# Twenty-two blocks of the last stage taken through their first norm inside the edge-message stage

## The chip, the cores and the metric

The kernel runs on 1 core of a Trainium2 chip. The time is the device time of one execution in microseconds (us), the median of a few runs. The engines are TensorE (PE in the profile, PEld for its weight loads), VectorE (DVE), ScalarE (ACT), GpSimd (POOL) and the DMA queues, which SyncE (SP), ACT and POOL issue to.

## The reference, cut to what matters

There are N = 100000 nodes with 256 features and E = 25000 edges, sorted by `dst`; everything is float32.

```python
def reference(x, src, dst, edge_weight, ...):
    agg = segment_sum(x[src], dst, N)                 # first graph layer
    z = (1 + eps) * x + agg
    t = relu(batchnorm(z @ W1 + b1, g1, bt1))         # 256 -> 512, statistics over all nodes
    u = t @ W2 + b2 + x                               # 512 -> 256
    x1 = layernorm(x + relu(batchnorm(u, g2, bt2)))   # the "first norm", per row
    support = x1 @ LW.T                               # second graph layer
    agg2 = segment_sum(edge_weight[:, None] * support[dst], src, N)
    return layernorm(x1 + agg2)                       # the "second norm", per row
```

The second layer needs `x1` only for the rows that `dst` names, so the kernel computes these rows by themselves for its messages, and `x1` of all nodes later.

## The kernel before, in words

The program is a chain of blocks (`nc.Block()`); within one, each engine has its own instruction list, ordered by semaphores, and at its end all engines meet.

1. Edge stage of the first layer (0 to about 900 us): gathers of `x[src]`, sums by `dst`, adds into the table `agg` in DRAM.
2. Gram stage (about 900 to 1350 us): statistics of the first batchnorm.
3. Convolution stage (to 3596.6 us): 195 blocks of 512 rows and a short one; writes `u` to `ubuf` and x at the `dst` rows to `xdst`, zeroes the table `agg2` (198 writes of 1 MB by SP, L640), and sums u and its square on POOL. At its end PE adds these sums over partitions (L726), and DVE makes scale and shift of the second batchnorm (L836 to L851). SP's list ends with a wait until all zeroes have landed.
4. Message stage (to 4322.6 us): 98 groups `g` of 256 edges. Per group SP loads 256 KB of x (`rx`, L940) and POOL gathers 2 x 128 rows of u (`ru`, L959). DVE scales, shifts, applies relu, adds x and takes row statistics (L1042 to L1073, `group`); ACT takes the square root (L1100) and makes the messages (`msg`, L1107); PE merges edges of one node by a selection matrix and turns the result in one product (`pturn`, L1167); ACT copies it out (`turned`, L1114); PE multiplies by LW (`comb`, L1177); ACT copies to `sums` (L1120); POOL adds 2 x 128 rows into `agg2` by indirect DMA (L968). A row may occur in two groups, so each add waits until the one before it has landed (`m_added`). `ru`, `rx`, `msg`, `sums` have ERING = 4 buffers. POOL's order in the loop is gather of g + 2, add of g - 4. In the last 36 groups SP also loads blocks 0 to 5 of u and x for the next stage, one pair of 1 MB transfers after every sixth group (L948, L949).
5. Last stage (to 5392.4 us): 98 blocks of 1024 rows (97 and one of 84 partitions), EBUF = 6 buffers each for `un` (u), `xn` (x, then x1) and `an` (agg2, then the result). For each block: PE turns u (L1254), ACT applies batchnorm and relu (`relu`, L1289), PE turns back (L1265), DVE adds x (`add_x`, L1397) and takes row statistics (`stats`, L1402), ACT and DVE form the inverse deviation (L1297, L1298, L1366 to L1384), ACT scales (`scaled`, L1314): this is x1. The second half: DVE adds agg2 (L1414) and takes statistics, ACT forms the result (`result`, L1303) and issues the store (L1309). ACT's list per step is relu of half 0 of b + 1, store of b - 4, scaled of b - 1, deviation, relu of half 1, result of b - 3, deviation of b - 2. Loads of u and x are issued by SP, of agg2 by POOL.

Of the kernel before, what the change touches and what calls it, by code (L numbers as in the profile page):

```python
# [13 lines left out]
K = 2  # L14
# [5 lines left out]
EBUF = 6  # L20
KA = 4
# [72 lines left out]
def gnn(nc, x, src, dst, ew, W1, b1, g1, bt1, W2, b2, g2, bt2, eps_gin, LW, out):  # L94
# [12 lines left out]
    with whole:  # L107
# [472 lines left out]

        ph = ExitStack()
# [10 lines left out]
        usum = sb("usum", [128, G, D], f32, ph)  # L592
        qsum = sb("qsum", [128, G, D], f32, ph)
        st2 = sb("st2", [128, 4, D], f32, ph)
# [28 lines left out]
        with ph, nc.Block() as block:  # L623
# [47 lines left out]
            def _(pe):  # L671
# [51 lines left out]
                pe.wait_ge(s2, 1)  # L723
                for j, t in enumerate((usum, qsum)):
                    for g in range(G):
                        last = nc.tensor.matmul(pt[j][:, 0:D], ones[:, :], t[:, g, :], start=(g == 0), stop=(g == G - 1))  # L726
                last.then_inc(p2, 1)
                pe.wait_ge(s2, 15)
                for j, t in enumerate((scale2, bias2)):
                    for h in range(KD):  # L730
                        last = nc.tensor.transpose(pt[2 + j][:, h * 128:(h + 1) * 128], t[:, h * 128:(h + 1) * 128], ident[:, :])
                last.then_inc(p2, 1)

            @block.scalar
            def _(act):
# [38 lines left out]
                act.wait_ge(s2, 6)  # L774
                nc.scalar.activation(st2[:, 3, :], st2[:, 2, :], ACT.Sqrt).then_inc(p2, 1)

            @block.vector
            def _(dve):
# [49 lines left out]

                n = [1]

                def mark(ins):
                    n[0] += 1
                    ins.then_inc(s2, 1)
                    dve.wait_ge(s2, n[0])
                dve.wait_ge(p2, 1)
                mark(nc.vector.tensor_scalar(st2[:, 0, :], pt[0][:, 0:D], 1.0 / N, None, ALU.mult))  # L836
                mark(nc.vector.tensor_scalar(st2[:, 1, :], pt[1][:, 0:D], 1.0 / N, None, ALU.mult))
                mark(nc.vector.tensor_tensor(st2[:, 2, :], st2[:, 0, :], st2[:, 0, :], ALU.mult))
                mark(nc.vector.tensor_tensor(st2[:, 2, :], st2[:, 1, :], st2[:, 2, :], ALU.subtract))
                mark(nc.vector.tensor_scalar(st2[:, 2, :], st2[:, 2, :], 0.0, EPS, ALU.max, ALU.add))  # L840
                mark(nc.vector.tensor_tensor(st2[:, 0, :], st2[:, 0, :], rows2[:, 0, :], ALU.add))
                dve.wait_ge(p2, 2)
                mark(nc.vector.reciprocal(st2[:, 1, :], st2[:, 3, :]))
                refine(mark, st2[:, 1, :], st2[:, 2, :], st2[:, 3, :])
                mark(nc.vector.tensor_tensor(scale2[:, :], st2[:, 1, :], rows2[:, 1, :], ALU.mult))
                mark(nc.vector.tensor_tensor(st2[:, 2, :], rows2[:, 0, :], st2[:, 0, :], ALU.subtract))
                mark(nc.vector.tensor_tensor(st2[:, 2, :], st2[:, 2, :], scale2[:, :], ALU.mult))
                mark(nc.vector.tensor_tensor(bias2[:, :], st2[:, 2, :], rows2[:, 2, :], ALU.add))
                dve.wait_ge(p2, 3)
                for j in range(2):  # L850
                    mark(nc.vector.tensor_copy(cols2[:, j * KD:(j + 1) * KD],  # L851
                                               pt[2 + j][:, 0:KD * 128].rearrange("p (h c) -> p h c", c=128)[:, :, 0]))

            @block.gpsimd
            def _(pool):
# [31 lines left out]
                pool.sem_inc(s2, 1)  # L887
# [7 lines left out]
        ph = ExitStack()  # L895
        rx = [sb(f"rx{s}", [128, K, D], f32, ph) for s in range(ERING)]
        ru = [sb(f"ru{s}", [128, K, D], f32, ph) for s in range(ERING)]
# [4 lines left out]
        mcnt = [sb(f"mcnt{s}", [128, K], f32, ph) for s in range(ERING)]  # L902
        diag = [sb(f"mdiag{s}", [128, K, 128], f32, ph) for s in range(2)]
        target = [sb(f"mtarget{s}", [128, K], i32, ph) for s in range(ERING)]
        stat = sb("mstat", [128, K, 6], f32, ph)
        mv = sb("mmv", [128, K, 2], f32, ph)
        mrs = sb("mrs", [128, 4, K], f32, ph)
        keyrow = [ps(f"mkeyrow{s}", 512, ph) for s in range(2)]
        pturn = [ps(f"pturn{s}", KD * K * 128, ph) for s in range(2)]
        comb = [ps(f"mcomb{s}", K * D, ph) for s in range(2)]  # L910

        mx_loaded = [sem(f"mx_loaded{s}") for s in range(ERING)]
        mu_gathered = [sem(f"mu_gathered{s}") for s in range(ERING)]
        m_picked = sem("m_picked")
# [18 lines left out]
        m_added = sem("m_added")  # L933

        with ph, nc.Block() as block:
            @block.sync
            def _(sp):
                def load(g, slot, use):
                    after(sp, m_msg, g - ERING + 1)
                    sp.dma_start(rx[slot][:, :, :].rearrange("p k d -> p (k d)"),  # L940
                                 xdst[bass.ds(g, 1)].rearrange("a p r -> (a p) r")).then_inc(mx_loaded[slot], 16)

                first = max(0, NG - 6 * EBUF)
                over(sp, 0, first, ERING, load)
                for s in range(EBUF):
                    for g in range(first + 6 * s, min(first + 6 * s + 6, NG)):
                        load(g, g % ERING, g // ERING)
                    sp.dma_start(un[s][:, :, :].rearrange("p g d -> p (g d)"), block_of(uve, s, 128)).then_inc(un_loaded[s], 16)  # L948
                    sp.dma_start(xn[s][:, :, :].rearrange("p g d -> p (g d)"), block_of(xve, s, 128)).then_inc(xn_loaded[s], 16)  # L949
                for g in range(first + 6 * EBUF, NG):  # L950
                    load(g, g % ERING, g // ERING)

            @block.gpsimd
            def _(pool):
                def gather(g, slot, use):
                    pool.wait_ge(m_picked, g + 1)
                    pool.sem_inc(pool_passed, 1)
                    for k in range(K):
                        pool.indirect_dma_start(ru[slot][:, k, :], None, ubuf,  # L959
                                                IOA(ap=picked[slot][:, k:k + 1], axis=0)).then_inc(mu_gathered[slot], 16)  # L960

                def add(g, slot, use):
                    pool.wait_ge(m_sums, g + 1)
                    pool.wait_ge(m_target, g + 1)
                    after(pool, m_added, g * (16 * K))
                    pool.sem_inc(pool_passed, 1)
                    for k in range(K):
                        pool.indirect_dma_start(agg2, IOA(ap=target[slot][:, k:k + 1], axis=0), sums[slot][:, k, :], None,  # L968
                                                compute_op=ALU.add).then_inc(m_added, 16)

                def both(g, slot, use):
                    gather(g + 2, *back(slot, use, -2))
                    add(g - 4, slot, use - 1)

                for g in range(6):
                    gather(g, g % ERING, g // ERING)
                over(pool, 4, NG - 2, ERING, both)
                for g in range(NG - 6, NG):
                    add(g, g % ERING, g // ERING)
                pool.wait_ge(m_added, NG * 16 * K)  # L980

            @block.vector
            def _(dve):
                sc = scale2[:, :].unsqueeze(1).to_broadcast([128, K, D])
                bi = bias2[:, :].unsqueeze(1).to_broadcast([128, K, D])

                def pick(g, slot):
                    after(dve, m_y, g - ERING + 1)
                    nc.vector.tensor_copy(picked[slot][:, :], gdst[:, group_columns(g)]).then_inc(m_picked, 1)

                def scales(g):
# [22 lines left out]
                    def weigh():  # L1014
                        dve.wait_ge(m_small, g * 5 + 4)
                        nc.vector.tensor_tensor(r, r, wgt[:, group_columns(g)], ALU.mult).then_inc(m_small, 1)
# [7 lines left out]
                def choose(g, slot):  # L1024
                    dve.wait_ge(m_sel, g + 1)
                    nc.vector.scalar_tensor_tensor(out=mcnt[slot][:, :], in0=mcnt[slot][:, :], scalar=2.0,
                                                   in1=sdiff[:, group_columns(g)], op0=ALU.min, op1=ALU.mult).then_inc(m_aim, 1)

                def aim(g, slot, use):
                    after(dve, m_added, (g - ERING + 1) * (16 * K))  # L1030
                    dve.wait_ge(m_aim, g + 1)
                    nc.vector.tensor_tensor(target[slot][:, :], mcnt[slot][:, :], sbase[:, group_columns(g)],
                                            ALU.add).then_inc(m_target, 1)

                def group(g, slot, use, small, picks=True, aims=True):


# [3 lines left out]
                    dve.wait_ge(mu_gathered[slot], (use + 1) * (16 * K))  # L1041
                    nc.vector.tensor_tensor(ru[slot][:, :, :], ru[slot][:, :, :], sc, ALU.mult).then_inc(m_a, 1)  # L1042
# [3 lines left out]
                    nc.vector.tensor_tensor(ru[slot][:, :, :], ru[slot][:, :, :], bi, ALU.add).then_inc(m_b, 1)  # L1046
                    between()
                    if picks:
# [415 lines left out]
```

## Time and profile before

| | us |
|---|---|
| median of 3 runs (lowest, highest) | 5395.79 (5395.79, 5397.48) |
| the profiled execution's own time | 5394.05 |
| its span, first to last instruction | 5392.4 |
| busy in the span: PE, DVE, ACT, POOL | 4017.2, 3813.5, 3023.6, 2561.7 |
| mean granted TensorE clock | 0.861 |

All times below are from the profiled execution, counted from the start of its span. "Busy" is time in which an instruction of the engine runs; instructions that issue a DMA from SP or ACT are not counted. The share of DMA is the mean busy share of the 16 DMA engines. What a wait cost is read from the instruction that stood behind it.

### The profile page before, as it was taken

To read this page: it belongs to the slowest core of one execution; us is meant where nothing else is said; L and a number is where in the kernel's file an instruction comes from. 1 tells how busy PE (TensorE), PEld (TensorE's weight loads), DVE (VectorE), ACT (ScalarE), POOL (GpSimd) and SP (SyncE) were. 2 spreads that over 40 slices of the span, in tenths; PEclk is the share of its full clock that TensorE was granted. 3 is DMA by queue.
4 is the path that set the end of the run, shared out by engine and by line. 5 is a ranking of instruction groups with operands and counts; after the bars stand their busy time and mean duration, and the time that the engine had idled before them with its cause. 6 is when DMAs were issued, how large, how long until landed. Compare 5 with 4: busy or idle time off the path is not lost. (4 is left out here: it accounts for less than half of the span.)

```text
span 5392.4 us, 86631 instructions
## 1 busy us (share of the span) xinstructions
PE 4017.2 (74%) x26830; PEld 2983.3 (55%) x26830; DVE 3813.5 (71%) x6389; ACT 3023.6 (56%) x5247; POOL 2561.7 (48%) x1586
## 2 busy tenths in 40 slices
PE   8133327887999999999999999976776555555553
PEld 6122224444677777777777777755665454555553
DVE  4111108998677777777777777766665489999998
ACT  1000003443566666666666666644443389999999
POOL 7167770000566666666666666658877600000000
PEclk9666669999999999999999999988778767677776
DMA  9955559997455555555555555545566579999997
GB/s 397 426 131 86 85 75 368 410 410 303 172 210 210 210 208 208 208 208 208 208 209 209 209 208 208 207 172 114 116 127 153 114 307 395 396 394 395 396 394 270
DMA packets 342604, 1312.22 MB, mean 243 GB/s; under 512 B 46066, under 2 KB 98034, under 8 KB 267194
## 3 DMA queue, kind: packets, MB, share of 16 engines
q1 hardware_dynamic: 198358, 873.99, 42.6%
q0 software_dynamic: 98752, 230.92, 18.1%
q10 hardware_dynamic: 45428, 206.53, 9.4%
q8 instruction: 30, 0.49, 0.0%
q14 instruction: 36, 0.29, 0.0%
HBM read 821.77 MB, written 489.49 MB: 243 GB/s over the span
## 5 line engine op out<-in xcount | busy, mean ns | idle before, releaser
L792 DVE TENSOR_TENSOR tl<-tf,th 128x512 f16<-128x512 f32 (+1 forms) x784 | 1054.9, 1401 | 266.7 <-ACT th L745 266.7
L863 POOL TENSOR_TENSOR usum<-usum,ub 128x1024 f32<-128x1024 f32 x196 | 643.9, 3285 | 667.8 <-DVE ub L805 667.7
L705 PE MATMUL pc<-w2h,th 128*128 128x256 f16 x3136 | 855.4, 273 | 1.4 <-DVE ub L805 1.4
L707 PE MATMUL pc<-w2h,tl 128*128 128x256 f16 x3136 | 855.4, 273 | 0.0
L706 PE MATMUL pc<-w2l,th 128*128 128x256 f16 x3136 | 855.3, 273 | 0.0
L757 ACT ACTIVATE sq<-ub 128x1024 f32<-128x1024 f32 x196 | 207.2, 1057 | 779.0 <-DVE ub L805 779.0
L1265 PE MATMUL wr<-ident,wt 128*128 128x128 f32 x1568 | 317.6, 369 | 437.8 <-ACT wt L1289 437.8
L742 ACT ACTIVATE tf<-pt,bias,scale 128x512 f32<-128x512 f32 (+1 forms) x784 | 612.1, 781 | 9.5 <-PE pt L695 9.5
L745 ACT ACTIVATE th<-pt,bias,scale 128x512 f16<-128x512 f32 (+1 forms) x784 | 616.1, 786 | 0.0
L396 PE MATMUL comb<-rows_x,sel 128*128 128x256 f32 x980 | 269.9, 440 | 456.1 <-DMA rows_x<-in_x,gsrc 300.3
L866 POOL TENSOR_TENSOR qsum<-qsum,sq 128x1024 f32<-128x1024 f32 x196 | 548.9, 2800 | 0.0
L1265 PEld LDWEIGHTS wr<-ident,wt 128*128 128x128 f32 x1568 | 250.6, 189 | 499.5 <-ACT wt L1289 499.3
L1229 POOL DMA_DIRECT2D an<-agg x98 | 51.8, 529 | 974.5 <-DMA out_dram<-an 965.0
L396 PEld LDWEIGHTS comb<-rows_x,sel 128*128 128x128 f32 x980 | 218.8, 226 | 524.4 <-DMA rows_x<-in_x,gsrc 318.1
L695 PE MATMUL pt<-zh,w1h 128*128 128x512 f16 x1568 | 467.3, 380 | 5.4 <-issue 3.0
L547 PE MATMUL pg<-zz 128*128 128x512 f16 (+1 forms) x1568 | 396.6, 353 | 98.4 <-DVE zz L471 98.4
L695 PE MATMUL pt<-zl,w1h 128*128 128x512 f16 x1568 | 467.1, 380 | 0.0
L695 PE MATMUL pt<-zh,w1l 128*128 128x512 f16 x1568 | 466.8, 379 | 0.0
L251 ACT COPY sums<-comb 128x1024 f32<-128x1024 f32 x49 | 49.6, 1012 | 721.7 <-PE comb L396 444.7
L327 DVE TENSOR_TENSOR diag<-ident,kdst 128x512 f32<-128x512 f32 x49 | 34.1, 695 | 574.3 <-PE keyrow L387 574.2
L286 POOL DMA_INDIRECT agg<-sums,tdst x196 | 308.9, 1576 | 231.9 <-issue 213.6
L1303 ACT ACTIVATE an<-an,ers 128x256 f32<-128x256 f32 (+1 forms) x784 | 397.1, 601 | 6.8 <-DVE ers L1384 6.7
(181 smaller groups left out, 9732.8 us busy)
## 6 DMA issues: line engine op xcount, KB each, us to landing
agg<-zrows SPq DMA_DIRECT2D x198, 1024.0 KB, 9.7
xb<-in_x SPq DMA_DIRECT2D x195, 512.0 KB, 9.5
ab<-agg SPq DMA_DIRECT2D x195, 512.0 KB, 8.8
xc<-in_x SPq DMA_DIRECT2D x195, 512.0 KB, 4.6
ac<-agg SPq DMA_DIRECT2D x195, 512.0 KB, 5.6
ubuf<-ub ACTq DMA_DIRECT2D x195, 512.0 KB, 4.7
un<-ubuf SPq DMA_DIRECT2D x97, 1024.0 KB, 9.1
xn<-in_x SPq DMA_DIRECT2D x97, 1024.0 KB, 7.3
```

The costliest lines, as they stand in the source:

```text
L396: last = nc.tensor.matmul(comb[g % 2][:, k * D:(k + 1) * D], sel[g % ASEL][j][:, k * 128:(k + 1) * 128], rows_x[g % AROWS][:, j, :], start ...
L695: last = nc.tensor.matmul(pt[m][:, 0:n], w, mv, start=(j == 0), stop=(j == len(terms) - 1))
L705: nc.tensor.matmul(o, th[s][:, k, c], w2h[:, k, :], start=(k == 0), stop=False)
L706: nc.tensor.matmul(o, th[s][:, k, c], w2l[:, k, :], start=False, stop=False)
L707: last = nc.tensor.matmul(o, tl[s][:, k, c], w2h[:, k, :], start=False, stop=(k == KH - 1))
L742: nc.scalar.activation(tf[:, m, 0:n], pt[m][:, 0:n], ACT.Relu, bias=bias1[:, m:m + 1], scale=scale1[:, m:m + 1])
L745: nc.scalar.activation(th[b2][:, m, 0:n], pt[m][:, 0:n], ACT.Relu, bias=bias1[:, m:m + 1], scale=scale1[:, m:m + 1]).then_inc(relu_done, 1)
L792: nc.vector.tensor_tensor(tl[s][:, m, 0:n], tf[:, m, 0:n], th[s][:, m, 0:n], ALU.subtract).then_inc(tl_ready, 1)
L863: nc.gpsimd.tensor_tensor(usum[0:P], usum[0:P], ub[s][0:P], ALU.add).then_inc(usum_done, 1)
L866: nc.gpsimd.tensor_tensor(qsum[0:P], qsum[0:P], sq[0:P], ALU.add).then_inc(u_summed, 1)
L1265: last = nc.tensor.transpose(wr[half][0:P, g * D + h * 128:g * D + (h + 1) * 128], wt[half][:, h, g * P:(g + 1) * P], ident[:, :])
L1303: last = nc.scalar.activation(an[s][0:P, g, :], an[s][0:P, g, :], ACT.Identity, bias=ers[0:P, 1, s % 2, 2, g:g + 1], scale=ers[0:P, 1, s % ...
```

## The change

**Order and data.** NX = 22 full blocks get x1 within the message stage ("early" blocks, in numbers 0 to 21). Blocks 0 to 15 are written to DRAM, into the table `agg`, whose contents are no longer needed. Blocks 16 to 21 stay in the six `xn` buffers. The last stage runs through a list `order`: first the six kept blocks, then the 76 others with the 16 stored ones spread among them. An early block is in the second half only.

```diff
+NX = 22
+EPART = 4
+URING = 6
...
+        KEPT = min(NX, EBUF)
+        NSTORED = NX - KEPT
+        order, early_next, full_next = [(NSTORED + i, None) for i in range(KEPT)], 0, NX
+        others = NE + 1 - KEPT
+        for i in range(others):
+            if (i * NSTORED + others // 2) % others >= others - NSTORED:
+                order.append((early_next, None))
...
+            else:
+                order.append((full_next, full_next - NX))
```

**SP in the message stage.** Eight quarters (two blocks) of u and x are loaded before the first group, then one quarter of u and one of x per group; in the last 25 groups also quarters of u for the first six full blocks.

```diff
+                for e in range(2):
+                    for q in range(EPART):
+                        load_early(e, q)
+                first = NG - EPART * EBUF - 1
+                for g in range(NG):
+                    load(g)
+                    load_early(g // 4 + 2, g % 4)
+                    if 0 <= g - first < EPART * EBUF:
+                        preload((g - first) // EPART, (g - first) % EPART)
```

A quarter is two of the eight rows of each of 128 partitions: 2 KB per partition, 256 KB.

**POOL.** Six `ru` buffers; the indices are read from `gdst` and `tsrc` and no longer copied, so DVE's copy L989 and the waits on it go.

```diff
+                for g in range(URING):
+                    gather(g)
+                for g in range(NG):
+                    add(g)
+                    if g + URING < NG:
+                        gather(g + URING)
```

**DVE** per group, behind the group's own work (and every fourth group the four small steps of the inverse deviation, `early_inverse`):

```diff
+                    nc.vector.tensor_tensor(y, fwr[:, :], y, ALU.add).then_inc(f_y, 1)
...
+                    last = nc.vector.bn_stats(fest[:, e % 2, q, :],
+                                              xn[e % EBUF][:, 2 * q:2 * q + 2, :].rearrange("p g d -> p d g"))
...
+                for g in range(NG):
+                    group(g, scales(g - 1) if g else [])
...
+                    if 0 < g <= 4 * NX:
+                        early_y(g - 1)
+                        if late:
+                            late.pop(0)()
+                        early_stats(g - 1)
```

**ACT** per group: first its instructions of before (turn of g - 2, message of g - 1, deviation of g, spread of g + 2, evacuate of g - 3), then `early_relu` (2 activations of 128x256), `early_store` (256 KB, blocks 0 to 15) and `early_scaled` (2 activations of 128x256):

```diff
+                for g in range(NG + 3):
...
+                    if g < 4 * NX:
+                        early_relu(g)
+                    if g >= 5 and (g - 5) % 4 == 0 and (g - 5) // 4 < NX:
+                        early_deviation((g - 5) // 4)
+                    if g >= 11:
+                        early_store((g - 11) // 4, (g - 11) % 4)
+                    if g >= 7 and (g - 7) // 4 < NX:
+                        early_scaled((g - 7) // 4, (g - 7) % 4)
```

**PE** per group: turn(g - 2), spread(g + 1), combine(g - 3), then `early_turn(g)` and `early_back(g - 1)`, four transposes each. The turning product of a group is merged: for each half and each j one matmul over (j + 1) * 128 columns, which makes 4 matmuls of what were 6, of the same number of columns.

```diff
-                        for k in range(K):
-                            for j in range(k, K):
-                                o = h * K * 128 + k * 128
-                                last = nc.tensor.matmul(pturn[slot % 2][:, o:o + 128], msg[slot][:, j, h * 128:(h + 1) * 128],
-                                                        sel[slot][j][:, k * 128:(k + 1) * 128], start=(j == k), stop=(j == K - 1))
+                        o = h * K * 128
+                        for j in reversed(range(K)):
+                            last = nc.tensor.matmul(pturn[g % 2][:, o:o + (j + 1) * 128], msg[slot][:, j, h * 128:(h + 1) * 128],
+                                                    sel[slot][j][:, :], start=(j == K - 1), stop=(j == 0), skip_group_check=True)
```

**Statistics of the second batchnorm.** The sums over partitions (L726) and the chain L836 to L851 move from the end of the convolution stage to the head of the message stage, behind the meeting of all engines and in front of group 0. SP's wait for the zeroes stays at the end of the convolution stage.

**Last stage.** Same operations, walking `order`:

```diff
+                for i in range(EBUF, NE + 1):
+                    b, f = order[i]
+                    if f is not None and f >= EBUF:
+                        sp.wait_ge(e_ut, (f - EBUF + 1) * 2)
+                        load_u(sp, b, NX + f)
+                    sp.wait_ge(e_v, (i - EBUF + 1) * 2)
+                    load_x(sp, b, held(i), xve if f is not None else x1v)
```

The loops of both stages, which before ran in hardware loops of 4 or 6 steps, are written out in full.

## Rows read from the trace of the kernel before

**Rows 1.** Stretches: length, busy us of each engine (instructions), TensorE clock, DMA share, GB/s.
```profile
3624.10:4270.40 646.30, 443.63 (x2051) 380.82 (x2051) 399.46 (x1847) 274.61 (x649) 506.12 (x365) 0.81 0.61 130
4270.40:4322.60 52.20, 10.82 (x52) 9.26 (x51) 5.54 (x27) 6.62 (x13) 22.30 (x14) 0.64 0.32 38
4322.60:4400.00 77.40, 49.34 (x269) 45.90 (x270) 63.20 (x119) 60.46 (x132) 4.31 (x8) 0.68 0.73 284
4400.00:5320.00 920.00, 526.71 (x2773) 470.27 (x2771) 889.86 (x1825) 919.96 (x2083) 45.89 (x87) 0.71 1.00 395
5320.00:5392.40 72.40, 17.40 (x96) 15.09 (x96) 53.25 (x116) 60.38 (x139) 1.61 (x3) 0.59 0.44 170
```

**Rows 2.** Order of time, last stage, one step of ACT and DVE: start, length, instruction.
```profile
4699.90 3.31 ACT L1314 ACTIVATE xn<-xn,ers 128x256 f32<-128x256 f32 x8
4704.94 4.05 ACT L1303 ACTIVATE an<-an,ers 128x256 f32<-128x256 f32 x8
4710.60 3.31 ACT L1314 ACTIVATE xn<-xn,ers 128x256 f32<-128x256 f32 x8
```

**Rows 3.** Groups of instructions, last stage, 4500 to 5000 us: count, busy us, mean ns, idle before.
```profile
L1402 DVE BATCH_NORM_STATS2 est<-xn 128x6 f32<-128x512 f32 x188 | 128.5, 697 | 1.6
L1397 DVE TENSOR_TENSOR xn<-wr,xn 128x1024 f32<-128x1024 f32 x94 | 113.8, 1210 | 14.9 <-PE wr L1265 14.8
```

**Rows 4.** Stretch of the gram stage, which only loads; columns as in rows 1.
```profile
1000.00:1200.00 200.00, 161.76 (x1879) 96.88 (x1878) 189.13 (x158) 81.60 (x79) 0.00 (x0) 1.00 1.03 410
```

**Rows 5.** Order of time, message stage: POOL through one burst; SP's pair of loads.
```profile
4073.81 1.62 POOL L968 DMA_INDIRECT agg<-msums,mtarget  x1 [0.56 <-issue]
4075.73 1.60 POOL L968 DMA_INDIRECT agg<-msums,mtarget  x1 [0.30 <-issue]
...
4084.60 1.62 POOL L968 DMA_INDIRECT agg<-msums,mtarget  x1 [4.33 <-DMA agg<-msums,mtarget]
...
4074.32 0.44 SPq L948 DMA_DIRECT2D un<-ubuf  x1
```

**Rows 6.** Waits of POOL, message stage: in total, times, longest.
```profile
POOL agg L968 <- DMA agg<-msums,mtarget: 24.3, 6, 4.3
```

**Rows 7.** Order of time: two of the last adds, nothing beside them; the next stage's first loads.
```profile
4303.66 1.55 POOL L968 DMA_INDIRECT agg<-msums,mtarget  x1 [3.08 <-DMA agg<-msums,mtarget]
4310.09 1.55 POOL L968 DMA_INDIRECT agg<-msums,mtarget  x1 [3.01 <-DMA agg<-msums,mtarget]
```

**Rows 8.** Groups of instructions, message stage, 3700 to 4000 us; columns as in rows 3.
```profile
L968 POOL DMA_INDIRECT agg<-msums,mtarget x88 | 144.2, 1638 | 29.4 <-issue 25.1 <-ACT msums L1120 4.3
L959 POOL DMA_INDIRECT ru<-ubuf,picked x88 | 100.4, 1141 | 26.8 <-issue 26.8
L1042 DVE TENSOR_TENSOR ru<-ru,scale 128x512 f32<-128x512 f32 x44 | 30.5, 693 | 94.4 <-DMA ru<-ubuf,picked 94.4
```

**Rows 9.** The same stretch, 3700 to 4000 us; columns as in rows 1.
```profile
3700.00:4000.00 300.00, 210.15 (x962) 183.85 (x963) 190.68 (x883) 130.65 (x308) 244.09 (x176) 0.77 0.59 115
```

**Rows 10.** Head of the message stage: DMA up to 3597; statistics; first group; first add.
```profile
3592.00:3594.00 2.00, 0.00 (x0) 0.00 (x0) 1.86 (x5) 0.00 (x0) 0.00 (x0) 0.50 1.02 422
3594.00:3597.00 3.00, 1.11 (x4) 0.71 (x4) 1.24 (x5) 0.00 (x0) 0.00 (x0) 0.50 0.14 60
...
3582.04 3.45 PE L726 MATMUL pt<-usum,ones 128*128 128x256 f32 x8 [6.08 <-POOLq L887]
3596.26 0.35 DVE L851 COPY cols<-pt 128x2 f32<-128x2 f32 x2 [1.27 <-PE pt L731]
3603.09 0.69 DVE L1042 TENSOR_TENSOR ru<-ru,scale 128x512 f32<-128x512 f32 x1 [5.63 <-DMA ru<-ubuf,picked]
3624.10 2.05 POOL L968 DMA_INDIRECT agg<-msums,mtarget  x1 [1.70 <-ACT msums L1120]
```

**Rows 11.** PE in order of time: eight transposes at the full and at the half clock.
```profile
4327.84 1.04 PE L1265 MATMUL wr<-ident,wt 128*128 128x128 f32 x8
4336.82 1.91 PE L1265 MATMUL wr<-ident,wt 128*128 128x128 f32 x8
```

More of the change, by code:

```diff
@@ L937, in _, with load @@
             def _(sp):
-                def load(g, slot, use):
+                def load(g):
                     after(sp, m_msg, g - ERING + 1)
[L940 to L949, printed above, removed]
@@ L967, in add @@
                     for k in range(K):
-                        pool.indirect_dma_start(agg2, IOA(ap=target[slot][:, k:k + 1], axis=0), sums[slot][:, k, :], None,
+                        c = g * K + k
+                        pool.indirect_dma_start(agg2, IOA(ap=tsrc[:, c:c + 1], axis=0), sums[g % ERING][:, k, :], None,
                                                 compute_op=ALU.add).then_inc(m_added, 16)
[L971 to L979, printed above, removed]
+                for g in range(URING):
[4 more added lines that the diff above has]
+                        gather(g + URING)
                 pool.wait_ge(m_added, NG * 16 * K)
@@ new lines, in scaled @@
+                def scaled(i):
+                    if not 0 <= i <= NE or order[i][1] is None:
+                        return
+                    b, f = order[i]
+                    s, P = held(i) % EBUF, rows_of(b)
+                    act.wait_ge(e_c[0], f * 4 + 4)
+                    for g in range(EG):
+                        last = nc.scalar.activation(xn[s][0:P, g, :], xn[s][0:P, g, :], ACT.Identity,
+                                                    scale=ers[0:P, 0, f % 2, 0, g:g + 1])
+                    last.then_inc(e_x1, 1)
@@ L1349, in _ @@
+                relu(0, 0)
+                relu(0, 1)
+                for i in range(NE + 5):
+                    relu(i + 1, 0)
+                    store(i - 4)
+                    scaled(i - 1)
+                    deviation(i, 0)
+                    relu(i + 1, 1)
+                    result(i - 3)
+                    deviation(i - 2, 1)
                 for s in range(EBUF):
@@ L1432, in _ @@
-                sweep(dve, step)
-                for small in inverse(NE, 0, NE, TE):
-                    small()
-                second_half(NE - 1, (NE - 1) % EBUF, (NE - 1) // EBUF, 128, inverse(NE - 2, 1, NE - 2, 128))
-                second_half(NE, NE % EBUF, NE // EBUF, TE, inverse(NE - 1, 1, NE - 1, 128))
-                for small in inverse(NE, 1, NE, TE):
+                    dve.wait_ge(e_v, i * 2 + 2)
+                    stats(1, i, an[s], P, small)
+                for i in range(NE + 3):
+                    small = inverse(i - 1, 0)
+                    if i <= NE and order[i][1] is not None:
+                        b, f = order[i]
+                        add_x(i, 0)
+                        between(small)
+                        add_x(i, 1)
+                        dve.wait_ge(e_y, f * 2 + 2)
+                        stats(0, f, xn[held(i) % EBUF], rows_of(b), small)
+                    for late in small:
+                        late()
+                    late = inverse(i - 3, 1)
+                    second_half(i - 2, late)
+                    for small in late:
+                        small()
@@ L1438, in _ @@
+                for small in inverse(NE, 1):
                     small()
```

588 lines of the change are left out of this document (326 added, 262 removed).

## The prediction

> **What bounds the kernel now.** I read the page's 40 slices first (which engine is full in which stage), then one table of stretches for the two stages that the change touches, then the order of time in each, then the waits.
>
> *Last stage* [rows 1]. From 4400 to 5320 us ACT is busy 919.96 of 920 us, the DMA engines' share is 1.00 at 395 GB/s, and DVE is busy 889.86. Three resources are full together. One step takes 10.70 us (scaled begins at 4699.90 and again at 4710.60) [rows 2]. A block moves 4 transfers of 1 MiB, 4.19 MB, which at 395 GB/s is 10.6 us. So whatever one resource is relieved of, the next stands right behind it; this decides what the change can give here.
>
> *Message stage* [rows 1]. POOL is busy 506 of 646 us, the others less. But rows 8 show that each of POOL's four indirect DMAs per group has some 0.3 us of "issue" before it, which brings POOL to full: 2 x (1.638 + 1.141) + 4 x 0.31 = 6.8 us per group. From the first add at 3624.10 to 4270.4 there are 91 periods of 646.3 us; POOL waited 24.3 us in six long stalls, where it would have stood 0.3 each [rows 6], so a period without them is (646.3 - 24.3 + 1.8) / 91 = 6.85 us. The six stalls are the six pairs of 1 MB loads: the pair is issued at 4074.32, the add of 4073.81 is followed by the next only at 4084.60, 10.79 us later [rows 5]. A second chain is nearly as long: an add waits until the one before has landed, and with nothing beside it that takes 6.43 us (4303.66 to 4310.09) [rows 7]. So the slack behind POOL's own 6.85 us is 0.4 us.
>
> **The change part by part**, against the span of 5392.4 us; the execution took 1.65 us more, and its 5394.05 is 1.7 below the median shown.
>
> *1. Last stage, what it moves.* Before, of 98 x 4 MiB transfers 12 were loaded ahead: 380 x 1.0486 = 398.5 MB. After: 76 full blocks x 4, less 6 u loads ahead, 298; 16 stored blocks x 3 (x1, agg2, out), 48; 6 kept x 2, 12; 358 transfers, 375.4 MB. At 395 GB/s: 1008.8 us before, 950.4 after, 58.4 less. The stage took 1069.8 us (4322.6 to 5392.4), so ramp and drain cost 61 us: in the first 77.4 us only 284 GB/s, in the last 72.4 only 170 [rows 1]. The drain stays. The ramp gets shorter, as six kept blocks need only agg2 and begin storing at once: I take 8 us; bounds 0 and 21 (77.4 x (1 - 284/395)).
>
> Are the engines below this? ACT: a kept or stored block needs result and one deviation, 4.05 + 0.3 [rows 2]: 76 x 10.7 + 22 x 4.35 = 909 us. DVE: per block 8 statistics of 0.70, 4 additions of 1.2 and small steps fill the step of 10.7 to 0.967; an early block drops half of it: (76 x 10.35) + (22 x 5.4) = 905 us. Both are below 950, so DMA sets the pace, and the 138 us that ACT loses are mostly not gained. If DMA could carry the 410 GB/s of rows 4 (a stage that only loads), its 375.4 MB would take 916 us. I take 395, from the row with this mix. Sum of part 1: -58.4 - 8 = **-66** (from -58 to -100).
>
> *2. Head of the message stage.* Before, the statistics ran from 3582.04 to 3596.6 while the zero writes still drained: DMA is at 422 GB/s until 3594 and nearly idle afterwards [rows 10]. SP's wait for these zeroes stays in the convolution stage, and the statistics now begin behind it, at 3594.5 + 0.4 for the meeting of engines. They take the same 14.6 us, so group 0 begins at 3609.5 instead of 3603.1: +6.4. The gathers are now beside them, and the 5.6 us which DVE stood for them are gone (counted in this). From group 0 to the first add were 21.0 us; four groups with the added DVE work between them, partly waited for anyway, make +3 more. **+9** (from 0, if the zeroes land sooner, to +15).
>
> *3. Stalls that go.* The pairs of 1 MB are gone: 24.3 - 1.8 = -22.5 us. Their u part comes as 24 quarters.
>
> *4. What each group gains in work.* DVE: an addition of 128x512, 0.6 to 0.7 (half of 1.21, L1042 as upper end), statistics 0.70 [rows 3, 8], inverse steps 0.2 on average, less the index copy: +1.5 us. DVE is busy 190.7 / 44 = 4.33 us per group [rows 9], so 5.85. ACT: four activations of 3.31 / 8 = 0.41 and a part of a deviation, +1.9 on 130.65 / 44 = 2.97: 4.9. PE: eight transposes, 1.04 us at the full clock (2.4 GHz) and 1.91 at the half [rows 11], on 4.78. All stay below 6.85; DVE's work hides in the 94.4 / 44 = 2.1 us that it stood for gathers [rows 8]. The merged product has the same columns; I give it nothing (0 to -0.2 us of PE, off the path). Copy L989 and its waits: nothing, POOL never stood for them in the steady state.
>
> *5. What the quarters do to the adds.* Per group SP now moves 0.52 MB more, ACT 0.26 MB in 64 groups. None of it is waited for, blocks being loaded two ahead, but it shares the DMA engines with the add whose landing has 0.4 us of slack. Price from the burst: 2.1 MB are 5.3 us at 395 GB/s and lengthened the adds' chain from 6.43 to 10.79, by 4.4, 82% of their time. The same 82% of 0.52 MB is 1.1 us, of 0.26 MB 0.55: the chain is 6.43 + 1.65 = 8.1 us if everything falls in the adds' way, and POOL's 6.85 holds if nothing does. SP issues about when an add begins (4074.32 beside 4073.81), and a transfer of 1.3 us can be half done when the second add's descriptors are written, 3.5 us later. Half in the way: 6.43 + 0.82 = **7.25 us** per group, my value. Then 91 x 7.25 - (646.3 - 22.5) = +36.
>
> The Trainium skill, "DMA: Bandwidth & Descriptors", section "Queues, rings and completion order", says that each DMA engine takes turns between the queues, whole packets at a time. By this rule each of the two adds waits for at most one packet of SP's queue, not for a whole burst, and smaller transfers bound the harm; with packets of one quarter the bound would be about the 1.3 us of two quarters, which gives 7.7 us without the stores. The burst of rows 5 agrees with either reading, since it held two transfers for two adds.
>
> *Sum.* 5392.4 - 66 + 9 - 22.5 + 36 = 5348.9; with 1.65: **5350.5 us**, 0.8% less. The last six adds alone and the change of stage (52.2 us) stay.
>
> **Rivals.**
>
> *A. The quarters cost nothing.* POOL keeps 6.85 us: -36. For it: 256 KB is moved in every group already, and the chain did not suffer; against: only 0.4 us of slack. Time 5314.
>
> *B. DMA is not the limit of the last stage.* It carries 410 GB/s and the stage falls to ACT and DVE, 909 us: -41 more. For: ACT without a gap for 920 us proves that DMA was not behind it. Against: share 1.00, with 395 where pure loads reach 410. Time 5310; together with A 5275.
>
> *C. The other side: every quarter and store falls in the adds' way.* The period becomes 8.1 us, for 88 groups 0.85 more than my value: +75, **5425**. For: of the burst 82% did; ACT's stores come at a third moment of the group. It decides from a period of 7.76 us on (5350.5 + 88 x 0.5 is the time of before).
>
> *D. PE at the half clock paces the message stage.* Its 4.78 us are at a mean clock of 0.77 [rows 9], 3.7 at the full one; at 0.5 that is 7.4 + 1.9 = 9.3 us per group, time 5530. Against: the gram stage, busy 162 of 200 us, has clock 1.00 [rows 4]; and at the mean clock of before, 0.77, the work is 6.2 us, under the pace of the adds.
>
> *E. The change gives little.* In the mixed order full blocks starve behind stored ones or the ramp grows, and the last stage gains only 30 us: 5387. For: buffers come free in the order of the list, and SP's waits are in one line. Against: each stored block comes after five or six others, and six buffers of each kind even out more than that difference.
>
> **How the numbers follow.** Chances: forecast (5325 to 5383) 0.50, A 0.13, B 0.08, C 0.15, D 0.03, E 0.11. About 0.2% (10.8 us) is what a measurement can tell from no change. Faster takes the forecast, A and B: 0.71; same is E, 0.11; slower is C and D, 0.18. The range goes down to 5300 (A or B, not both) and up to 5422, nearly to C; the forecast's own is 5325 to 5383.
>
> **What would show it.** First add near 3633; then periods of 7.1 to 7.4 us, with POOL's waits of 0.4 to 0.8 us for the landing of adds in front of L968's successor instead of six of 4; DVE near 5.9 busy per group; the last stage near 1003 us, with ACT no longer full, DMA at 1.00 and about 395 GB/s. The forecast is wrong if adds come over 7.8 us apart, if DVE waits for the early transposes, or if the last stage is shorter than 970 us (B) or longer than 1030 (E).

## The result: 0.41% slower, and where the profile after puts it

The changed kernel takes 5419.19 us (median of 5, 5411.47 to 5422.06) against 5395.79 us (5391.49 to 5397.94); the ratio is 1.0041 with a 95% interval of 1.0029 to 1.0052. The forecast was 5350.5 us and a gain of 0.8%; the change costs time instead. The profiled execution of the kernel after took 5411.96 us with a span of 5410.0, against 5392.4 before.

First the table of stretches of the kernel after (length, busy us and instructions of PE, PEld, DVE, ACT and POOL, TensorE clock, DMA share, GB/s). It is cut at the first add, the 92nd add, the first load of the last stage, and the ramp and drain of that stage.

```profile
3635.90:4357.40 721.50, 486.86 (x2322) 414.64 (x2320) 501.71 (x2003) 415.48 (x1028) 499.77 (x364) 0.86 0.78 186
4357.40:4406.40 49.00, 18.39 (x75) 15.09 (x75) 9.42 (x45) 9.97 (x22) 24.22 (x16) 0.72 0.36 46
4406.40:4484.00 77.60, 23.79 (x144) 22.14 (x144) 60.86 (x119) 50.66 (x112) 6.36 (x12) 0.67 0.92 354
4484.00:5340.00 856.00, 397.10 (x2229) 360.08 (x2230) 788.15 (x1616) 802.07 (x1811) 43.90 (x84) 0.73 0.99 392
5340.00:5410.00 70.00, 11.49 (x62) 9.67 (x60) 47.39 (x105) 53.40 (x123) 1.61 (x3) 0.56 0.44 167
```

Set against [rows 1], the four terms of the difference of the spans are:

| stretch | before | after | difference | forecast |
|---|---|---|---|---|
| up to the first add | 3624.1 | 3635.9 | +11.8 | +9 |
| 92 adds (91 periods) | 646.3 | 721.6 | +75.3 | +13.5 |
| last six adds, change of stage | 52.2 | 49.0 | -3.2 | 0 |
| last stage | 1069.8 | 1003.6 | -66.2 | -66 |

The last stage gave what it was to give. One term alone, the adds, is 62 us too small in the forecast and turns a gain into a loss.

The waits of POOL for others in the message stage of the kernel after, 3640 to 4330 us (in total, times, longest), show how the adds lost their pace:

```profile
POOL agg L1007 <- DMA agg<-msums,tsrc: 81.6, 28, 5.1
POOL agg L1007 <- ACT msums L1225: 29.1, 16, 4.7
POOL agg L1007 <- DVE tsrc L1090: 11.6, 14, 2.7
```

Before, POOL stood six times, 24.3 us, for the landing of an earlier add [rows 6]; now 28 times, 81.6 us, and another 29.1 us for ACT's copy of the sums, for which it stood 5.8 us before (3640 to 4270 us; the kernel after has its 29.1 us within that stretch too):

```profile
POOL agg L968 <- ACT msums L1120: 5.8, 19, 0.3
```

So there are two paths on which the adds lost time: the landing of the add before, 57 us more, and the sums that are to be added, 23 us more. POOL's own busy time is 499.8 us against 506.1 [rows 1]: it does the same work and waits more.

How the waits are spread matters more than their sum. These are first adds of a pair in order of time (the second of each pair stands 1.9 us behind); the last bracket is POOL's idle time and what ended it:

```profile
3839.70 1.62 POOL L1007 DMA_INDIRECT agg<-msums,tsrc  x1 [0.54 <-issue]
...
3847.37 1.62 POOL L1007 DMA_INDIRECT agg<-msums,tsrc  x1 [1.44 <-DMA agg<-msums,tsrc]
...
3857.18 1.62 POOL L1007 DMA_INDIRECT agg<-msums,tsrc  x1 [3.41 <-DMA agg<-msums,tsrc]
...
3864.74 1.62 POOL L1007 DMA_INDIRECT agg<-msums,tsrc  x1 [1.42 <-DMA agg<-msums,tsrc]
...
3871.54 1.62 POOL L1007 DMA_INDIRECT agg<-msums,tsrc  x1 [0.30 <-issue]
```

The periods are 7.67, 9.81, 7.56 and 6.80 us. Over the whole stretch, the **median period is 7.27 us** (6.86 before), but the mean is 7.93: of 91 periods 63 are below 8 us (mean 7.06), 13 are from 8 to 10, and 15 are of 10 us or more (mean 10.8). The kernel before had five of that length, at its pairs of 1 MB [rows 5].

Both paths are in the long periods. In 12 of the 15 POOL stands 3.9 to 5.1 us for a landing, in the other three 3.8 to 4.7 us for the sums. One of each kind, the adds that end periods of 11.22 and 10.36 us:

```profile
3794.11 1.85 POOL L1007 DMA_INDIRECT agg<-msums,tsrc  x1 [5.08 <-DMA agg<-msums,tsrc]
...
3825.29 1.90 POOL L1007 DMA_INDIRECT agg<-msums,tsrc  x1 [3.81 <-ACT msums L1225]
```

None of the last 17 periods is long. By then the stores are over and the loads thin out, and these periods take 6.92 us on average; the 74 before them take 8.16.

### The profile page after: what moved, and what is told of

Same layout as the page of the kernel before. It is cut to its first block and busy times, and to the rows that moved or that the text cites. A ratio compares the mean times of both kernels' runs of the same rounds, so it can differ in the third digit from the quotient of the medians.

```text
span 5410.0 us, 81806 instructions
## 1 busy us (share of the span) xinstructions
PE 3921.2 (72%) x26438; PEld 2897.3 (54%) x26438; DVE 3811.1 (70%) x6335; ACT 3037.9 (56%) x5335; POOL 2551.5 (47%) x1586
## 5 line engine op out<-in xcount | busy, mean ns | idle before, releaser
L1420 PE MATMUL wr<-ident,wt 128*128 128x128 f32 (+1 forms) x1216 | 236.2, 358 | 530.0 <-ACT wt L1443 529.9
L1420 PEld LDWEIGHTS wr<-ident,wt 128*128 128x128 f32 (+1 forms) x1216 | 188.2, 184 | 570.1 <-ACT wt L1443 569.9
L1007 POOL DMA_INDIRECT agg<-msums,tsrc x196 | 326.2, 1664 | 210.1 <-DMA agg<-msums,tsrc 91.0
```

The source lines that it names most:

```text
L1420: last = nc.tensor.transpose(wr[half][0:P, g * D + h * 128:g * D + (h + 1) * 128], wt[half][:, h, g * P:(g + 1) * P], ident[:, :])
```

## The experiments

Each run was made beside the kernel before on the same chip. The figure compared is the time from the first add to the 92nd, read from the order of time, since the last stage, from POOL's first load of agg2 to the end, took between 1003.1 and 1006.2 us in all variants with NX = 22. The runs e1 to e7 are one execution each, and five executions of the kernel after lie 10.6 us apart, so a difference of about 10 us between two of them is not certain. The theories at the start: **W**, the added work of DVE, ACT and PE costs the time; **T**, the transfers do; **S**, SP standing for a stored x1 does, and bunches the loads.

**No stores** (e1). Output without the 16 stored blocks' x1.

```
-                        sp.wait_ge(x1_stored[e % EBUF], e // EBUF * (16 * EPART))
+                        sp.wait_ge(f_x1, e - EBUF + 1)
 ...
-                    if e >= NSTORED:
-                        return
+                    return          # early_store
```

> Leaves out: the 64 quarter stores of x1 (blocks 0 to 15; the last stage reads what lies in the table). SP's wait for stored quarters becomes a wait for the scaled block. Measure: time from the first add of the message stage to the 92nd (721.6 us in the changed kernel, 7.93 us per group; 646.3 and 7.10 before). Theory T (the transfers stand in the way of the adds' landing, in proportion to their bytes): the stores are a fifth of the added 57 MB, so about 20 us go, to some 700 us. Rival S (SP is held by its wait for stored quarters and then issues several quarters at once): both the stores and the wait are gone, 40 us or more go, to 680 or less. Rival W (the added engine work delays the sums that POOL adds): nothing changes, 715 to 722.

Measured: 669.6 us instead of 721.6, time 5359.63. 16.8 MB of stores cost 52 us, with SP's wait for them counted in, which this run leaves out too. POOL's waits for others without them, 3640 to 4270 us (as in all such lists below):

```profile
POOL agg L1007 <- ACT msums L1225: 33.0, 22, 2.8
POOL agg L1007 <- DMA agg<-msums,tsrc: 29.2, 16, 2.9
POOL agg L1007 <- DVE tsrc L1090: 8.0, 15, 0.9
```

What went is the wait for landings, 81.6 to 29.2 us, with its longest ones: no period of 10 us is left.

**Engine work alone** (e2). As e1, and blocks 6 to 21 are not loaded (`if e >= EBUF: return` in `load_early`, the counts adapted); the engines do their early work on what lies in the tiles.

> Leaves out: the stores, and the loads of the early blocks 6 to 21 (they are computed from what lies in the buffers). All added engine work stays, and the preloads of u. Same measure. Theory T and rival S: the stage falls to near 91 x 6.85 = 623 us plus a few for the remaining quarters, 625 to 640. Rival W: it stays above 690.

Measured: 629.5 us, 6.92 per group, time 5323.3. The same stretch of 500 us, from 3700, in this kernel and then in the kernel after:

```profile
3700.00:4200.00 500.00, 360.96 (x1895) 311.19 (x1894) 406.35 (x1606) 335.27 (x837) 397.86 (x294) 0.94 0.63 124
```

```profile
3700.00:4200.00 500.00, 329.69 (x1561) 282.40 (x1562) 336.77 (x1331) 281.05 (x694) 333.57 (x244) 0.84 0.80 192
```

DVE is busy 406 of 500 us here, more than in the kernel after, and the adds still come at POOL's own pace (294 of POOL's instructions against 244). So neither DVE nor ACT nor PE sets the pace. W falls.

**Transfers alone** (e3). All quarter loads and stores stay, the early work of PE, ACT and DVE is left out; waits are turned to the loads.

> Leaves out: all early work of PE, ACT and DVE; loads and stores of the early blocks stay, 256 KB each, chained by their own semaphores, so that the kept blocks hold plain x. Same measure. Theory T and S: nearly the whole of 721.6 stays, 690 or more. Rival W: it falls to 640 or less.

Measured: 729.6 us, time 5420.94, as slow as the kernel after with nothing of the added work. POOL's waits for others are mostly for landings:

```profile
POOL agg L1007 <- DMA agg<-msums,tsrc: 109.9, 37, 5.1
POOL agg L1007 <- ACT msums L1214: 10.7, 10, 2.7
```

T stands by both sides: the work is hidden, the traffic is not.

**x quarters two groups later** (e4). Computes everything. A loop of its own issues the quarter of x two groups behind that of u, so that the wait for `x1_stored` does not meet an unfinished store.

```
                     load_early(g // 4 + 2, g % 4)
+                    if g >= XLATE:
+                        load_early_x((g - XLATE) // 4 + 2, (g - XLATE) % 4)
```

> The whole computation. SP issues each quarter of x two groups later than the quarter of u, so that the quarters stored from the same buffer have landed by then and SP does not stand. Same measure. Rival S: 30 to 60 us go, to 660 to 690, and the time comes to 5360 to 5390. Theory T: the bytes are the same, under 15 us go.

Measured: 713.1 us, time 5403.69. What it took away is shown by SP's waits in the kernel after, 3640 to 4330 us, and by one of them in order of time:

```profile
SPq L962 <- ACT msg L1212: 386.4, 69, 11.4
SPq L973 <- DMA agg<-xn: 184.1, 16, 15.0
```

```profile
3830.05 0.48 SPq L970 DMA_DIRECT2D un<-ubuf  x1
3843.35 0.33 SPq L973 DMA_DIRECT2D xn<-in_x  x1
3843.72 0.45 SPq L962 DMA_DIRECT2D rx<-xdst  x1
3844.22 0.43 SPq L970 DMA_DIRECT2D un<-ubuf  x1
3844.69 0.43 SPq L973 DMA_DIRECT2D xn<-in_x  x1
3846.75 0.33 SPq L962 DMA_DIRECT2D rx<-xdst  x1
```

Once per block SP stood up to 15 us for a store, 184 us in all. Then it issued seven transfers within 5 us: the bunch. In e4 SP stands for nothing but messages from the first group to the last, yet the stretch is only 8.5 us shorter and there are 11 long periods instead of 15. So S is worth 8.5 us at most in this run, which is within what two executions differ by.

SP's stand does set when the long periods come. A block is four groups, and in the kernel after 13 of the 15 fall on two of the four places in it; in e3 12 of 14 fall on one place. In e4 they are spread evenly (3, 3, 3 and 2). Without the stand they come at other times, and nearly as often.

**Stores turned into reads** (e5). The direction of the 64 stores on ACT's queue is swapped, with the same place, size, moment and waits; x1 is then not what it should be.

```
-                    act.dma_start(part_of(x1v, e, q), part(xn[e % EBUF], q)).then_inc(...)
+                    act.dma_start(part(xn[e % EBUF], q), part_of(x1v, e, q)).then_inc(...)
```

> The 64 quarter stores of x1 are turned round: ACT's queue reads the same 256 KB from the same place in DRAM into the same SBUF tile at the same point of the loop, under the same waits (so the output no longer holds the right x1). Stores cost 52 us of the 721.6 us from the first add to the 92nd when they were left out. Theory D (direction: writes to DRAM hurt the adds, which themselves read and write DRAM, more than loads do): the reads cost what other loads cost, 16.8 MB x 1.2 us/MB = 20 us, so 690 us (680 to 700). Theory Q (a third queue beside the two, or ACT's moment in the group, whatever its direction): 715 to 725 us.

Measured: 718.7 us, with 16 long periods, time 5412.24. Theory D falls: that the transfers are writes is not what costs. Theory Q's 715 to 725 us hold, and the next run tests it.

**Stores issued by SP** (e6). Computes everything.

```
+                    early_store((g - 13) // 4, (g - 13) % 4)     # SP, behind load(g)
                     load_early(g // 4 + 2, g % 4)
...
-                    if g >= 11:
-                        early_store((g - 11) // 4, (g - 11) % 4)  # ACT
```

> The same 64 quarter stores, issued by SP behind the group's own load and two groups later, instead of by ACT. Computes everything. Theory Q (the third queue or ACT's moment is what costs): at most 695 us from the first add to the 92nd. Theory D (direction): 715 us or more; SP now also stands for x1 once per block, and by what SP's standing for a store gave before (8.5 us in all) up to 730.

Measured: 709.4 us, time 5396.36. This lies between the two expectations, at most 695 and at least 715: the same bytes on one queue, issued two groups later, cost 80 of the 92 us above e2. The long periods fall from 15 to 5, but those from 8 to 10 us rise from 13 to 30, and POOL stands more often and less long:

```profile
POOL agg L1015 <- DMA agg<-msums,tsrc: 76.4, 34, 4.4
POOL agg L1015 <- ACT msums L1233: 30.4, 20, 2.9
```

So a third queue, or ACT's moment in the group, explains 12 us at most; the rest stays with one queue. The Trainium skill says in "DMA: Bandwidth & Descriptors", section "Issuing engines are not separate DMA queues", that whichever engine starts them, transfers run on the same 16 DMA engines and interleave. The trace agrees, with the landing waits at 76.4 us on one queue and 81.6 on two.

**Stores alone** (e7). All stores and all work, blocks 6 to 21 not loaded; DVE waits for the store of the tile before it overwrites it.

> All stores and all engine work of the 22 early blocks stay, but blocks 6 to 21 are not loaded (their values are what lies in the tiles), so 33.5 MB of loads are gone. Theory D, additive: the stores cost their 52 us by themselves, 629.5 + 52 = 681 us from the first add to the 92nd (672 to 690). Theory S (sum: it is only the total traffic above what the period leaves free that costs, so that either half alone is cheap): 650 us or less, as the 16.8 MB of stores alone are half of the loads that cost 40.

Measured: 645.3 us, time 5331.81. The theory that this expectation calls S (the sum of the traffic costs, not each part) holds, the additive one falls. POOL's waits:

```profile
POOL agg L1007 <- DVE tsrc L1090: 15.7, 26, 1.1
POOL agg L1007 <- ACT msums L1227: 15.1, 14, 2.5
POOL agg L1007 <- DMA agg<-msums,tsrc: 14.6, 10, 2.5
```

With e1 and e2 this makes a table of two by two, us for 92 adds:

| | no stores | 16.8 MB of stores |
|---|---|---|
| no loads for blocks 6 to 21 | 629.5 (e2) | 645.3 (e7) |
| 33.5 MB of them | 669.6 (e1) | 721.6 (after) |

The stores cost 15.8 us where little else moves, 52.0 on top of the loads. Both kinds cost about 1 us per MB alone (15.8 / 16.8 and 40.1 / 33.5 is 0.94 and 1.20), which would give 685.4 together; **36.2 us come from their meeting**. SP's stand for stores is in the last cell alone, so up to 8.5 us of the 36.2 (e4) can be that. The table is made of four single executions, and the 36.2 us are good to some 10 us by the spread above.

**Only the kept blocks, and the wait for zeroes moved** (e8). Computes everything.

```
-NX = 22
+NX = 6
 ...
-                sp.wait_ge(table2_zeroed, 16 * sh.NZ)     # end of the convolution stage
+                pool.wait_ge(table2_zeroed, 16 * sh.NZ)   # before the first add
```

> NX = 6: only the six blocks that stay in SBUF go through the first norm early, no x1 is stored, and the wait for the zeroed rows of agg2 stands on POOL before the first add instead of at the end of the convolution stage. Computes everything. By my account a stored block saves one 1 MiB transfer of the last stage (2.65 us) and costs (52 + 40) / 16 = 5.75 us in the message stage, a kept one saves two. So: first add about 12 us earlier than 3635.9, thus 3624; 92 adds about 640 us (629.5 for little traffic, and the full preload); 374 transfers in the last stage, 374 x 1.0486 / 0.395 = 993 us + 53 of ramp and drain = 1046; span 3624 + 640 + 49 + 1046 = 5359, time 5361, 0.65% under before. If instead a stored block pays (my account wrong), it comes out slower than the kernel without stores, over 5375.

Measured: **5349.6 us** (median of 4, 5348.14 to 5351.74), ratio to the kernel before 0.9917, interval 0.9900 to 0.9933. It beats both kernels. Its stretches: 92 adds; ramp, body and drain of the last stage.

```profile
3633.05:4259.84 626.79, 432.63 (x1813) 356.65 (x1813) 413.20 (x1811) 306.21 (x745) 493.94 (x365) 0.85 0.65 133
4310.00:4388.00 78.00, 32.31 (x176) 28.99 (x174) 65.15 (x127) 56.56 (x126) 6.42 (x12) 0.63 0.96 372
4388.00:5276.00 888.00, 509.61 (x2687) 455.35 (x2687) 858.74 (x1759) 887.99 (x2010) 43.81 (x83) 0.71 1.00 395
5276.00:5346.00 70.00, 15.93 (x84) 13.60 (x82) 51.49 (x115) 58.48 (x135) 1.61 (x3) 0.58 0.44 169
```

The 92 adds take 626.8 us, 19.5 less than before, since the six stalls of some 10 us are gone and little takes their place (POOL's landing waits are 4.5 us in this stretch, 24.3 before); the last stage takes 1036.3, 33.5 less. The ramp carries 372 GB/s instead of 284 [rows 1]. The account per stored block follows from this run and the kernel after, which differ by 16 of them (and the zero wait): the last stage gives 33.2 / 16 = 2.1 us for each, the adds pay 94.8 / 16 = 5.9. It took 11 us less than I had expected of it: I had the adds at 640 and the last stage at 1046, and missed the other way at the head (below).

## Why the prediction was wrong, point by point

**Last stage (part 1): right in kind and size.** The account by transfers, 375.4 MB at 395 GB/s plus ramp and drain, gave 1003 us; measured 1003.6. The ramp ran at 354 GB/s instead of 284 and the body at 392; ACT is busy 802 of 856 us, no longer full. ACT's work, 906 us in the stage, is the forecast's 909. Rivals B (under 970) and E (over 1030) are out.

**Head (part 2): right in kind, one cause missing.** Group 0 began at 3610.56, forecast 3609.5. From there to the first add it took 25.3 us, forecast 24. But the reason isn't the early work alone. DVE in order of time, kernel after:

```profile
3610.56 0.69 DVE L1102 TENSOR_TENSOR ru<-ru,scale 128x512 f32<-128x512 f32 x1
3615.75 0.69 DVE L1117 SCALAR_TENSOR_TENSOR rx<-ru,rx 128x512 f32<-128x512 f32 x1 [3.10 <-DMA rx<-xdst]
```

SP issues 16 quarters, 4 MB, before the first group's own load, which thus leaves at 3603.89 us; in the kernel before SP began with it. I had counted every instruction of the moved statistics and not the queue that the group's load stands in. In e8 the same two rows show it in full:

```profile
3604.10 0.69 DVE L1102 TENSOR_TENSOR ru<-ru,scale 128x512 f32<-128x512 f32 x1
3613.21 0.69 DVE L1117 SCALAR_TENSOR_TENSOR rx<-ru,rx 128x512 f32<-128x512 f32 x1 [7.01 <-DMA rx<-xdst]
```

There group 0 begins 6.5 us earlier, DVE stands 7.0 instead of 3.1 us for x, and the first add is only 2.8 us earlier, at 3633.05. I had expected 12. That it is the queue is read from these rows and was not tried by itself. (First adds of the variants with the head of the kernel after lie between 3630.2 and 3636.3, so 2.8 us is within what this moment varies.)

**Stalls (part 3): they went, and came back in another form.** The pairs of 1 MB are gone, but the 15 periods of 10 us or more are as long as each of the five before (10.5 to 10.9 us), and three times as many. The term of -22.5 us holds for the pairs and is swallowed by part 5. In e8, with few quarters, no period is over 8.4 us.

**Work (part 4): right in what matters, a little high.** With 38 groups in 3700 to 4000 us, DVE is busy 5.49 us per group (forecast 5.85), ACT 4.58 (4.9) and PE 5.33 at clock 0.83 (4.78 and 1.0 to 1.9, thus 5.8 to 6.7). All stay below the period, and e2 shows that they can run at 6.92 us. The merged turning product wasn't undone by itself. Its busy time per group is 174.3 / 88 = 1.98 us against 195.6 / 92 = 2.13 before. The mean granted clock of the stage is 0.86 against 0.81, and by the two clocks alone 2.13 would become 2.0, so no gain of the merging is shown. Rows of both message stages:

```profile
L1308 PE MATMUL pturn<-msel,msg 128*128 128x256 f32 (+1 forms) x703 | 174.3, 404 | 221.5 <-issue 221.5
```

```profile
L1167 PE MATMUL pturn<-msel,msg 128*128 128x128 f32 x1102 | 195.6, 345 | 186.1 <-issue 128.3 <-ACT msg L1107 57.7
```

**Quarters against adds (part 5): the step that failed.** It put half of the 1.65 us of transfer per group in the adds' way, 6.43 + 0.82 = 7.25 us per group, and took this for the mean of all periods. The mean is 7.93: 1.50 us above the free chain of 6.43 where 0.82 were put. These 0.68 us in 91 periods are the 62 us. Three things in the step were wrong.

*The half.* It was a middle value between two bounds, and no row stood behind it. A mean over such periods doesn't lie in the middle, as a lost microsecond isn't paid back: the shortest of the 91 periods is 6.6 us, POOL's own pace.

*The upper bound.* With everything of one group in the way the step had 8.1 us. All 15 long periods are above it, 10.2 to 12.1 us. Part of that is the price. The bytes were priced at 395 GB/s, the rate of the last stage. Here the time that packets took, as a share of 16 engines' time (queue, packets, MB), is for SP before, for SP after and for ACT's stores after, each from the first add to the 92nd:

```profile
q1 hardware_dynamic: 14842, 36.45, 17.2%
```

```profile
q1 hardware_dynamic: 37833, 68.88, 32.5%
q10 hardware_dynamic: 9216, 16.78, 7.1%
```

That is 111 us before and 286 after, 175 us for 49.2 MB more, or 282 GB/s. The bytes took 1.4 times what they were priced at. How much of it is work and how much waiting these rows don't tell.

*The second path.* The step has only the landing of adds in it. The wait for the sums, 5.8 us before and 29.1 after, and longest 0.3 and 4.7, was put at nothing without a reason. In e1, which has the loads alone, it is larger than the wait for landings.

Times from DMA issue to landing, in the kernel before, without stores (e1) and in the kernel after, for the adds (min, median, max), 3700 to 4200 us:

```profile
DMA to landing us min/median/max: 3.7/3.9/9.2
```

```profile
DMA to landing us min/median/max: 3.7/4.6/7.1
```

```profile
DMA to landing us min/median/max: 3.7/4.7/9.2
```

The stores moved the median by 0.1 us and the end of the tail by 2.1 (the 9.2 before belongs to the pair of 1 MB in that stretch). The same working, put to the three cases, against the periods:

| | working: chain, or POOL's 6.85 | median | mean |
|---|---|---|---|
| stores alone (e7) | 6.43 + 0.28 = 6.71, so 6.85 | 6.95 | 7.09 |
| loads alone (e1) | 6.43 + 0.55 = 6.98 | 6.99 | 7.36 |
| both (after) | 6.43 + 0.82 = 7.25 | 7.27 | 7.93 |

It comes within 0.1 us of the median each time and misses the mean by 0.24, 0.38 and 0.68 us per group. That the median of the kernel after is 7.27 beside a forecast of 7.25 has to be called luck: no run shows half of the traffic in the way, and with the same traffic the medians of e3 to e6 are 7.32, 7.19, 7.20 and 7.44. The forecast needed the mean. The bounds of 6.85 and 8.1 held the mean, and not the single periods.

The period that I had worked out as a bound for the loads without the stores was 7.7 us. It came from the Trainium skill, "DMA: Bandwidth & Descriptors", section "Queues, rings and completion order", by which each DMA engine serves its queues in turn, a packet at a time. The working took a packet to be as large as a quarter. In the trace the 64 stores are 9216 packets (the row of q10 above), 144 to a quarter, so the 1.3 us do not follow from the rule. Nor do they bound a period: the run without stores has a mean of 7.36 us, but 18 of its periods are over 8 us, the longest 9.56. In the kernel after a wait for a landing lasts up to 5.1 us, in the run without stores up to 2.9.

**Rival C** gave 5425 and came within 6 us of the result, but its mechanism, every quarter and every store in the way and thus an even 8.1 us, is not what happened: 34 of 91 periods are still below 7 us and 15 are of 10 us or more. Its deciding point was right: it named 7.76 us as the period at which the gain is lost, and the mean period is 7.93. Adds over 7.8 us apart were also named as a sign that the forecast is wrong. I gave it 0.15. The burst row, which cost 82% of its length, was the only measurement of traffic beside adds, and I went by half of it with nothing measured to support the half. **A** is out (adds pay), **D** too (PE's clock is 0.86).

**What stays open.** That loads and stores together cost some 36 us more than each alone is measured, not explained. The direction does not explain it (e5), the queue 12 us of it at most (e6), SP's stand 8.5 at most (e4). The bytes that are under way in a period don't explain it alone either: of two periods of 10.6 us, from 3718.91 and from 4126.64 us, the first moved 3.08 MB and the second 1.68.

One reading goes with the runs but is not shown by them: SP's next loads and ACT's store are both released by the same message of ACT (SP waits for L1212's output, ACT's store comes right behind it, 3808.53 and 3809.46), so more quarters are in flight at once while adds and gathers are too. Of the 64 stores, 42 are issued within 0.5 us of SP's load of a group's x. Against it stands e4, where 54 are and the stretch is no longer.

For the second path the order of time shows one case. ACT stands 3.49 us for DVE's scales before its message at 3822.60 (L1212), and behind this message in its list is the copy of the sums of an earlier group, at 3824.37; the add of 3825.29 waits for it. ACT's longest such wait is 8.3 us, 4.5 before. Late gathers may be behind it: DVE's longest wait for one is 7.3 us, 3.3 before, though its waits for gathers are fewer in total (159.1 us against 180.9, 3640 to 4270 us), as it has more work between them. A kernel that copies the sums ahead of the message and one that joins e4 with e6 would test these readings; neither was tried.

## What to carry to other kernels

Price background traffic next to a chain of dependent small DMAs by its tail and not by its mean share, and look for a second path by which the traffic reaches the chain, here the gathers and sums. Do the account per unit moved on both sides before choosing how many: here one stored block gives 2.1 us in the stage that it leaves and costs 5.9 in the one that it enters, while the six kept blocks came with adds that were no slower; taking six blocks instead of 22, with the wait for the zeroes moved, turned +0.41% into -0.83%. When work is moved into a stage that has idle engines, check the resource that isn't an engine: DVE, ACT and PE took it all at 6.92 us per group, and the DMA engines, at a mean share of 0.61 before and 0.78 after, did not.

## What the runs showed of the hardware that was not expected

- Transfers interfere at a mean share far below full. 124 GB/s with share 0.63 (e2) leave the adds at 6.92 us, 192 GB/s with share 0.80 (after) bring them to 7.93, while the same DMA engines carry 395 in the last stage.
- In this stage 256 KB reads cost the adds what 256 KB writes in their place do: 718.7 and 721.6 us, one execution each.
- The same bytes cost more in company: 16.8 MB of stores 15.8 us with few loads beside them and 52.0 with 33.5 MB more of them.
- Joining two queues into one, two groups later, changes the shape of the delays (5 long periods instead of 15, 30 middle ones instead of 13) and their sum by 12 us of 92.
